# Spare TensorE products beside the first and the last batch of a conditioned linear-attention block

## The diff under test

The change adds a helper that issues products of 512 columns whose result nobody reads, and calls it in four places: three products after the bias columns of the first batch, three after the late transposes, eleven in the last batch once its y is divided (`y_ready`), and two ahead of each of the last three transposes of y. They write bank 2 (first batch) and bank 4 (last batch).

```diff
+        SPARE_BANK_FIRST, SPARE_BANK_LAST = 2, 4
...
             def last_transpose_y(n):
                 for t in range(T):
+                    if t:
+                        spare_products(2, SPARE_BANK_LAST)
                     pe.wait_ge(yhat_ready, n * T + t + 1)
...
+            def spare_products(count, spare_bank):
+                for _ in range(count):
+                    nc.tensor.matmul(bank[spare_bank][:, :], lhsT=wk_hi[:, 0, 0:P], rhs=xT_hi[:, 0, :], start=True, stop=True)
...
                 for b in range(2):
                     project_out_half(b, O_BANKS_THIRD_LAST)
+                pe.wait_ge(y_ready, i * T + T)
+                spare_products(11, SPARE_BANK_LAST)
                 pe.wait_ge(tanh_ready, (i - 1) * C + C)
                 last_transpose_y(i)
...
             bias_columns()
+            spare_products(3, SPARE_BANK_FIRST)
             transpose_late()
+            spare_products(3, SPARE_BANK_FIRST)
             first_project_k_lo()
```

## What the kernel has to compute

```python
xn = _ln(x, ln_w, ln_b)
q = xn @ Wq + bq
k = xn @ Wk + bk + (1.0 - src_mask) * -1000000.0
q = softmax(q.reshape(b, t, h, dh), axis=-1)
k = softmax(k.reshape(b, t, h, dh), axis=1)
v = ((xn @ Wv + bv) * src_mask).reshape(b, t, h, dh)
att = einsum('bnhd,bnhl->bhdl', k, v)
y = einsum('bnhd,bhdl->bnhl', q, att).reshape(b, t, d)
scale, shift = split((silu(emb) @ W_emb + b_emb)[:, None, :], 2, axis=2)
hh = _ln(y, ln2_w, ln2_b) * (1.0 + scale) + shift
return x + silu(hh) @ W_out + b_out
```

## Baseline

| | |
|---|---|
| median of 3 runs | 189.77 us (189.37 to 190.21) |
| the profiled execution: own time, span | 190.05 us, 188.2 us |
| TensorE busy | 170.3 us (90% of the span) |
| VectorE busy | 153.4 us (82%) |
| ScalarE busy | 103.5 us (55%) |
| GpSimd busy | 77.9 us (41%) |
| mean granted TensorE clock | 0.964 |
| chain of waits, by engine | TensorE 83%, VectorE 10%, DMA 2% |

### Its profile

How to read it: one execution, slowest core, us unless ns; L and a number is a source line. 1 busy time by engine, 2 the same in 40 slices (tenths; PEclk the granted TensorE clock), 3 DMA queues, 4 the chain that set the end, 5 groups by cost and what they waited for, 6 DMA issues and landing times.

```text
span 188.2 us, 3520 instructions
## 1 busy us (share of the span) xinstructions
PE 170.3 (90%) x1078; PEld 149.5 (79%) x1078; DVE 153.4 (82%) x447; ACT 103.5 (55%) x217; POOL 77.9 (41%) x98
## 2 busy tenths in 40 slices
PE   0587989999999999999999999999999999891793
PEld 0155879889988998899989998999899988890592
DVE  2679869975999889898899789988995797678883
ACT  0631365066754776487639672968196917763230
POOL 4260407055236623662456246524663053009420
PEclk9999799999999999999999999999999999997569
DMA  5786453401000040005000600040002000000205
GB/s 146 199 329 255 141 194 116 167 25 30 5 0 2 2 171 0 0 0 167 0 0 0 167 0 0 0 160 7 0 0 111 0 0 0 0 5 0 111 0 223
DMA packets 6601, 12.86 MB, mean 68 GB/s; under 512 B 1576, under 2 KB 2744, under 8 KB 6592
## 3 DMA queue, kind: packets, MB, share of 16 engines
q1 hardware_dynamic: 6592, 12.76, 20.3%
HBM read 8.56 MB, written 4.19 MB: 68 GB/s over the span
## 4 chain that ended last, share of the span: by engine, by line
PE 83%; DVE 10%; DMA 2%; SPq 1%; POOL 1%; issue 1%; ACT 0%; DVEq 0%; POOLq 0%
PE bank L259 15%; PE bank L261 15%; PE bank L260 15%; PE bank L365 8%; PE bank L377 7%; PE bank L265 4%; PE bank L356 4%; PE bank L348 3%; PE bank L287 3%; PE bank L337 3%; DVE y_sb L628 3%; DMA wqv_raw<-in_L_cond_Wq 2%; PE bank L433 2%; PE bank L448 2%; DVE bqv_parts L690 1%; POOL rstd L927 1%
## 5 line engine op out<-in xcount | busy, mean ns | idle before, releaser
L950 POOL TENSOR_TENSOR h_lo<-h_full,h_hi 128x512 fp32r<-128x512 f32 x12 | 15.5, 1295 | 27.8 <-ACT h_hi L849 27.8
L259 PE MATMUL bank<-wqv_hi,xT_hi 128*128 128x512 f32 x64 | 26.2, 409 | 0.1
L261 PE MATMUL bank<-wqv_hi,xT_lo 128*128 128x512 f32 x64 | 25.8, 403 | 0.0
L814 ACT ACTIVATE k_exp<-k_exp,k_bias 128x512 f32<-128x512 f32 x16 | 11.4, 716 | 26.0 <-DVE k_bias L559 26.0
L260 PE MATMUL bank<-wqv_lo,xT_hi 128*128 128x512 f32 x64 | 25.7, 401 | 0.0
L945 POOL TENSOR_TENSOR x_all<-x_all,bo_all 128x1024 f32 (+1 forms) x8 | 19.2, 2406 | 15.4 <-DVE xhat L537 15.3
L925 POOL TENSOR_SCALAR var<-mv 128x4 f32<-128x4 f32 x16 | 5.7, 356 | 46.8 <-DVE mv L514 46.7
L564 DVE TENSOR_REDUCE q_max<-bank 128x8 f32<-128x256 f32 x32 | 13.4, 420 | 10.7 <-PE bank L265 10.6
L819 ACT ACTIVATE q_exp<-q_exp 128x256 f32<-128x256 f32 x32 | 13.1, 410 | 14.5 <-DVE q_exp L566 14.5
L927 POOL TENSOR_TENSOR rstd<-var,minus_half 128x4 f32<-128x4 f32 x16 | 16.7, 1045 | 1.3
L377 PE MATMUL bank<-att,qT 128*128 128x132 f32 x128 | 15.8, 277 | 0.0
(11 more groups left out here) (126 smaller groups left out, 447.9 us busy)
## 6 DMA issues: line engine op xcount, KB each, us to landing
x_all<-in_x SPq DMA_DIRECT2D x7, 512.0 KB, 3.8
out<-x_all SPq DMA_DIRECT2D x7, 512.0 KB, 2.8
mask_raw<-in_mask_BxSx_fk SPq DMA_DIRECT2D x8, 256.0 KB, 3.8
w_emb<-in_L_cond_W_emb SPq DMA_DIRECT2D x1, 1024.0 KB, 7.7
x_all<-in_x SPq DMA_DIRECT2D x2, 256.0 KB, 2.8
out<-x_all SPq DMA_DIRECT2D x2, 256.0 KB, 2.0
wk_raw<-in_L_cond_Wk SPq DMA_DIRECT2D x1, 256.0 KB, 3.5
wqv_raw<-in_L_cond_Wq SPq DMA_DIRECT2D x1, 256.0 KB, 3.7
```

The costliest lines, as they stand in the source:

```text
L259: nc.tensor.matmul(out_ap, lhsT=s_hi, rhs=m_hi, start=c == 0, stop=False)
L261: ins = nc.tensor.matmul(out_ap, lhsT=s_lo, rhs=m_hi, start=False, stop=c == C - 1 and last is None)
L950: nc.gpsimd.tensor_tensor(h_lo[:, c, :], h_full[:, c, :], h_hi[:, c, :].bitcast(F32), ALU.subtract).then_inc(h_lo_ready, 1)
```

## Timing with the edit

Run time went down by 1.1%.

The changed kernel takes 187.55 us (median of 6 runs, 186.79 to 188.00). The kernel before, run beside it, takes 189.53 us (median of 6, 189.37 to 190.21). The ratio is 0.9889, with a 95% interval of 0.9864 to 0.9914, which is 1.6 to 2.6 us off 189.5 us. The profiled execution took 187.47 us, with a span of 185.4 us and a mean granted clock of 0.995.

What follows compares the result with a forecast made beforehand. The prediction took TensorE at half clock to bound the kernel at both ends where the change acts. From 189.8 us it took 1.1 us (head) and 1.6 us (tail), giving 187.1 us, range 186.2 to 188.7.

Steps and rivals of the forecast that it cites:

- The clock stays full at both ends: First batch's query and value products and second-last batch's output products: spare products fill TensorE's gaps, ending its 0.50 clock there.
- The spare products cost 0.0 to 0.2 us: Head and tail: spare products stand almost wholly inside waits or fit between tiles, so cost the path 0.0 to 0.2 us.
- The head gives 1.4 us on TensorE and 1.1 us after VectorE and ScalarE have taken some back: First batch: some 7 products save 0.2 us each, 1.4 us; the query softmax takes a little back, leaving 1.1 us.
- The tail gives 1.6 us, since h_hi and h_lo limit it: Tail: TensorE saves 2.3 us, but the last projection waits for h_hi and h_lo (182.2 us), so about 1.6 us remain.
- The sum, 187.1 us: Whole kernel: 189.8 us less 1.1 us at the head and 1.6 us in the tail gives 187.1 us.
- If the clock falls late in the tail, 0.5 us is lost: Tail: if the clock falls late, between the pairs, perhaps 0.5 us of the tail's gain is lost.
- The other side, gaps too thin to hold the clock: Both ends: gaps stay too thin to hold the clock; spare products only delay key products and transposes, for 190.1 us.

## Afterwards

### Why the prediction was right

The main cause of the 2.0 us is that the spare products keep TensorE's granted clock at 1.00, where it fell to 0.50 before, in two places that lie on the path to the end. With the head's products alone the kernel took 0.9946 of the time before (0.9908 to 0.9983), with the tail's alone 0.9942 (0.9895 to 0.9989), and with both 0.9889 (0.9864 to 0.9914). With the same number of products of 8 columns instead of 512 in the same places it took 1.0014 (0.9975 to 1.0052): the instructions alone give nothing. The clock's worth shows without any edit, too. Of ten executions with the tail's products alone, the four with a mean granted clock of 0.995 to 1.000, in which the head cannot have fallen for 3.4 us as in the traces, had a median of 186.8 us, the six with 0.986 to 0.991 one of 188.2 us.

- *The clock stays full at both ends.* Right. All five traces with 512-column products at the head show 1.00 there, and all four with the tail's eleven products and pairs show 1.00 through the last projection. In all six timings of the changed kernel the mean granted clock was 0.995 or more. Where an end had no spare products, the head fell in four traces of four, and the tail in four of four. The traces make the head's fall look surer than it is: in the four executions just named it did not come, with nothing done at the head.
- *The spare products cost 0.0 to 0.2 us.* Right in the trace of the changed kernel, at the low end: the first query and value product still starts when VectorE has made the low weights (17.93 us, with the weights done at 17.88 us). It is not always so. In two other traces with the same six products at the head TensorE was late and ran without a pause up to that product, which started 0.18 us (without the tail's pairs) and 0.55 us (with one store left out) after the weights were done. As it otherwise starts some 0.05 us after them, the spare products cost an estimated 0.1 and 0.5 us on the path there. They came 0.23 us apart in the changed kernel, a little more than the 0.21 us that were forecast. The first transpose of y comes 1.51 us after VectorE starts on y, as it did before (1.50 us).
- *The head gives 1.4 us on TensorE and 1.1 us after VectorE and ScalarE have taken some back.* The first number is right, the second was too small: the stretch from the first query and value product to the transposes of q shrank from 9.59, 9.76 and 9.65 us in three traces of before to 8.23 us. Nothing was taken back, because the query softmax still waits for TensorE's last product: VectorE starts on the last tile of it at 24.77 us, after 0.75 us of idling. The middle carried the whole to the last batch: from the first transpose of q to VectorE's first normalised tile of y it takes 143.6 us before and after.
- *The tail gives 1.6 us, since h_hi and h_lo limit it.* The mechanism is right: the chain now runs through ScalarE's split of h, and TensorE waits 0.16 us for it. Against the first trace of the kernel before, VectorE's last additions come 1.70 us sooner in the tail. Two things were missed in the size. The forecast ended at VectorE and left out the stores: they now run back to back, and from the last additions to the end it takes 4.4 us instead of 3.9 us. With the second-last store cut from 512 KB to 32 KB it took 3.9 us, so this took back 0.5 us. And that trace was one draw. In another trace of the same kernel the clock rose at 179.1 us instead of 181.7 us, and the tail was 11.73 us long instead of 12.94 us; there is only 0.5 us to win in it before the stores, and 0.2 us with them.
- *The sum, 187.1 us.* The two errors lie on opposite sides: the head gave 1.4 to 1.5 us instead of 1.1 us, the tail, with the stores, 1.2, 0.2 and 1.2 us against the three traces of before instead of 1.6 us. Together that is 1.7 to 2.6 us, against 2.7 us in the sum, and the measured 187.55 us lies within the forecast range. That the sum came so close is in part luck.
- *If the clock falls late in the tail, 0.5 us is lost.* Wrong, where it was tried. In the trace without the pairs between the transposes the fall came at 174.0 us instead of 171.4 us, all 24 products of the second-last batch ran at half clock, and the tail took 13.41 us, 2.2 us more than in the changed kernel and 0.5 us more than before. That kernel took 188.39 us, 0.9981 of the time before (0.9950 to 1.0012). A late fall is the costly one, because the work comes late.
- *The other side, gaps too thin to hold the clock.* It did not come to pass with 512 columns. It did in the tail with 8 columns, where the clock fell at 172.6 and 173.0 us.

What stays open is how little would do at the head. With 8 columns the clock held there in both traces, but these were not typical executions. Their mean granted clock was 0.982 and 0.981, while eight of that kernel's ten timings had only 0.961 to 0.973, like most of the kernel before. So the clock was low for longer in those eight, which fits that this kernel shows no gain; whether it was so at the head or in the tail, no trace shows. The kernel before reached 0.981 to 0.982 in 8 of 31 timings, with no spare products at all. The two traces therefore do not show that 8 columns hold the head.

### What to carry to other kernels

Where a profile shows half clock on a chain of TensorE work right after a stretch of waits, spare products in the waits can buy the clock back at little cost, if they end before the awaited data come and write a bank that nobody needs at that time. They must cover the waits up to the work that is to run fast: a fill that stops halfway only moves the fall, and here it moved it onto the work (13.41 us instead of 12.94 us). Take the gain from several traces and from the granted clock of every timing, since whether and when the clock falls is not the kernel's own, and follow it to the last store, not to the last engine.

### What the runs showed of the hardware that was not expected

- The fall at the head came without a long wait. In the first trace before the change, the waits of TensorE ahead of it were 0.67, 0.36 and 0.73 us, and TensorE is recorded as busy for 2.31 of 3.40 us ahead of the fall; part of this are products of a single column.
- The clock's changes are not tied to the kernel. The tail's fall came 0.1, 0.8 and 0.1 us after the start of VectorE's first normalised tile of y in three traces of one kernel, and the rise 10.3, 7.6 and 10.3 us after it. The Trainium skill, page "TensorE: Matmul & The Clock Gate", section "What's actually happening", says that the hardware's look at activity is free-running and does not start anew with a kernel; these traces agree.
- In all eleven traces TensorE starts at half clock, though the stretches show 1.00 there: the trace's record of the clock has its first entry, of 1.00, only at 9.1 to 12.6 us, and what lies before it is shown and averaged as 1.00, too. The spacing of the first eight transposes of x tells the level. In the second trace of the kernel before they all start ahead of that entry (at 11.91 us) and follow each other at 0.21 us; in the changed kernel they all start behind it (at 9.61 us) and follow each other at 0.11 us. Their lines in the timeline of TensorE (start us, us for all eight):

```profile
9.94 1.97 PE L278 MATMUL bank<-ident,xhat 128*128 128x128 f32 x8
```

```profile
9.81 1.10 PE L279 MATMUL bank<-ident,xhat 128*128 128x128 f32 x8
```

The other nine traces agree: ahead of the entry the spacing is 0.21 us, behind it 0.11 us, but for the first of a row. Ahead of this rise TensorE had worked on the biases, from 6.4 to 7.4 us on. The Trainium skill, page "TensorE: Matmul & The Clock Gate", section "What's actually happening", says that the default state is throttled and that activity releases the throttle; these traces agree.
- The start of the kernel varies by itself. The first query and value product began between 17.26 and 18.94 us in eleven traces, and in three traces of the kernel before between 17.26 and 18.22 us. The moment of the first rise has a part in it: in the second and the third of these three, TensorE's first product of the biases starts at 6.44 and 6.43 us, the clock rises at 11.91 and 10.16 us, the last of the eight transposes starts at 11.49 and 10.84 us, and the first query and value product at 18.17 and 17.26 us. The spread of the start alone is half of what the whole change brings, and a reason why the timings of one kernel spread over 0.9 to 3.5 us.
- A 16 KB instruction load among the last stores may cost some 0.2 us; this rests on one pair of traces. With 8 columns the end took 4.1 us in the trace that has one and 3.9 us in the trace that has none, with the second-last store nearly equally far ahead of the last two (2.1 and 1.9 us).
